# Turned aggregation in two column halves, picked sources kept in PSUM, and a new order of work on ScalarE and VectorE, in a graph network layer

### Which function is being tuned?

```python
msg_in = concat([x[src], x[dst], edge_attr])          # 128 + 128 + 64 columns
messages = silu(msg_in @ W1 + b1) @ W2 + b2
aggregated = segment_sum(messages, dst) / clip(count, 1)
gate_in = concat([x, aggregated])
gate, transform = sigmoid(gate_in @ Wg + bg), tanh(gate_in @ Wt + bt)
updated = gate * x + (1 - gate) * transform
out = layernorm(x + layernorm(updated) * gamma + beta)
```

### Which lines change?

The aggregation is turned: the one-hot is now the stationary operand with 64 columns and the edge rows stream past it, with even tiles in the lower and odd tiles in the upper half of the output's partitions. ScalarE copies the two halves to SBUF (`keep_sums`), and one more matmul adds and turns them (`shift_sums`). The row of source numbers, loaded once for both picked slots, is copied by ScalarE into a free part of a PSUM bank, from which VectorE reads it. The node products of a block move into the next iteration, and ScalarE and VectorE get new orders.

```diff
-        srcb = [sb(f"srcb{q}", [P, P], U16) for q in range(NQ)]
+        srcb = sb("srcb", [P, NQ * P], U16)
+        psrcb = pna[:, KEPT:KEPT + NQ * P // 2]
...
+            def keep_sums(i, j):
+                act.wait_ge(agg_done, i * NG + (j + 1))
+                if not (first(i) and j < SUMS):
+                    act.wait_ge(shift_done, i * NG + (j + 1 - SUMS))
+                nc.scalar.activation(sums[j % SUMS][:, :], pagg[j % SUMS][:, 0:D], ACT.Copy).then_inc(sums_kept, 1)
+
+            def keep_sources(i):
+                act.wait_ge(srcb_in, i * 16 - 16 * (OPENING - 1))
...
+                nc.scalar.activation(psrcb, srcb[:, :].bitcast(F32), ACT.Copy).then_inc(srcb_kept, 1)
...
+                    if near(i, j, -1):
+                        keep_sums(*near(i, j, -1))
...
+                    if j == 0 and near(i, j, 3) and not first(near(i, j, 3)[0]):
+                        onehot_T(*near(i, j, 3))
+                    if j == 1 and closed(i, 1) is not None:
+                        stage_tanh(*in_turn(closed(i, 1)))
+                    if j == 1 and near(i, j, NG) and is_picked(*near(i, j, NG)):
+                        keep_sources(near(i, j, NG)[0])
                     silu(i, j)
...
                 for c in range(GT):
-                    nc.tensor.matmul(pagg[j % SUMS][:, 0:WIN], lhsT=h[:, j, c, :], rhs=onehot[:, j, c, :],
-                                     start=(c == 0), stop=(c == GT - 1))
+                    half_of = (c % 2) * WIN
+                    nc.tensor.matmul(pagg[j % SUMS][half_of:half_of + WIN, 0:D], lhsT=onehot[:, j, c, :],
+                                     rhs=h[:, j, c, :], start=(c < 2), stop=(c >= 2))
...
+            def shift_sums(i, j):
+                pe.wait_ge(sums_kept, i * NG + (j + 1))
+                nc.tensor.matmul(pagg[j % SUMS][:, D:D + WIN], lhsT=sums[j % SUMS][:, :], rhs=pair[:, :],
+                                 start=True, stop=True).then_inc(shift_done, 1)
...
                     if near(i, j, -1):
                         agg_products(*near(i, j, -1))
...
                     if j == 0 and closed(i, 1) is not None:
+                        node_x(*in_turn(closed(i, 1)))
+                        node_bias(*in_turn(closed(i, 1)))
+                    if near(i, j, 2) and not first(near(i, j, 2)[0]):
+                        pre_products(*near(i, j, 2))
...
+                    if near(i, j, -1):
+                        shift_sums(*near(i, j, -1))
...
                     if near(i, j, 1) and is_picked(*near(i, j, 1)):
-                        picked_rows((j + 1) % NG, HALF, NB).then_inc(pre_done, 1)
-                    if near(i, j, 2) and not first(near(i, j, 2)[0]):
-                        pre_products(*near(i, j, 2))
+                        picked_rows((j + 1) % NG, HALF, NB).then_inc(pre_done[(j + 1) % NG], 1)
+                    if near(i, j, 2) and is_picked(*near(i, j, 2)):
+                        open_picks(*near(i, j, 2))
...
+                row = psrcb[:, q * P // 2:(q + 1) * P // 2].bitcast(U16)
+                for b0 in range(lo, hi, SPAN):
                     pk = nc.vector.tensor_tensor(pick[q][:, b0:b0 + SPAN, :],
-                                                 srcb[q][:, :].rearrange("p (a e) -> p a e", a=1)
+                                                 row.rearrange("p (a e) -> p a e", a=1)
...
             def add_window(i, j, base):
-                dve.wait_ge(agg_done, i * NG + (j + 1))
+                dve.wait_ge(shift_done, i * NG + (j + 1))
```

More of the change, by code:

```diff
@@ L34 @@
 OPENING = 2
+AWAY = 4096
+KEPT = 384
 FEW = 2
@@ L135, in gnn_kernel @@
         ident16 = sb("ident16", [P, P], F16)
+        pair = sb("pair", [P, WIN])
+        sums = [sb(f"sums{r}", [P, D]) for r in range(SUMS)]
         dstb = sb("dstb", [P, NG, GT * P], I32)
@@ L201, in gnn_kernel @@
         pflag = pagg[1]
-        pfold = pna
+        pfold = pnx
+        psrcb = pna[:, KEPT:KEPT + NQ * P // 2]
         px = [pnx, pre[0]]
@@ L245, in gnn_kernel @@
         src16_out = sem("src16_out")
-        srcb_in = [sem(f"srcb_in{q}") for q in range(NQ)]
+        srcb_in = sem("srcb_in")
+        srcb_kept = sem("srcb_kept")
         part_ready = [sem(f"part_ready{k}") for k in range(PIECES)]
@@ L258, in gnn_kernel @@
         oh_ready = sem("oh_ready")
-        pre_done = sem("pre_done")
+        pre_done = [sem(f"pre_done{j}") for j in range(NG)]
         sum_done = sem("sum_done")
@@ L263, in gnn_kernel @@
         agg_done = sem("agg_done")
+        sums_kept = sem("sums_kept")
+        pair_ready = sem("pair_ready")
+        shift_done = sem("shift_done")
         added = sem("added")
@@ L415, in _, with load_sources @@
             sp.dma_start(src16_d, src16[:, :]).then_inc(src16_out, 16)
-            def load_sources(i, j):
-                q = PICKED.index(j)
+            def load_sources(i):
                 if not (isinstance(i, int) and i == OPENING):
                     take_waits(sp)
-                    sp.wait_ge(pick_ready[q], i - OPENING)
-                sp.dma_start(srcb[q][:, :],
-                             src16_d[bass.ds(i, 1), q * P:(q + 1) * P].to_broadcast([P, P])).then_inc(srcb_in[q], 16)
+                    sp.wait_ge(srcb_kept, i - OPENING)
+                sp.dma_start(srcb[:, :], src16_d[bass.ds(i, 1), :].to_broadcast([P, NQ * P])).then_inc(srcb_in, 16)
             def block_load(b, s=0):
@@ L437, in body @@
                     if not first(i):
-                        sp.wait_ge(pre_done, i * NG + (j - NG + 1))
-                    if is_picked(i, j + 1):
-                        load_sources(i, j + 1)
+                        sp.wait_ge(pre_done[j], i)
+                    if j == 0 and is_picked(i, PICKED[0]):
+                        load_sources(i)
                     base = load_base(sp, i, j)
@@ L634, in next_idx @@
                                      ACT.Copy).then_inc(idx_ready, 1)
+            def keep_sums(i, j):
[5 more added lines that the diff above has]
+                act.wait_ge(srcb_in, i * 16 - 16 * (OPENING - 1))
+                if isinstance(i, int) and i == OPENING:
+                    act.wait_ge(rowsT_ready, NG)
+                else:
+                    take_waits(act)
+                    for q in range(NQ):
+                        act.wait_ge(pick_ready[q], i - OPENING)
+                nc.scalar.activation(psrcb, srcb[:, :].bitcast(F32), ACT.Copy).then_inc(srcb_kept, 1)
             def silu(i, j):
                 if first(i):
-                    act.wait_ge(pre_done, j + 1)
+                    act.wait_ge(pre_done[j], 1)
                 else:
@@ L657, in body @@
                         break
-                    silu(i, j)
+                    if j == 0 and near(i, j, 3) and not first(near(i, j, 3)[0]):
[4 more added lines that the diff above has]
+                        keep_sources(near(i, j, NG)[0])
+                    silu(i, j)
+                    if first(i) and j == NG - 1:
+                        next_idx(1, 0)
+                    if j == 0 and closed(i, 1) is not None:
+                        stage_xg(*in_turn(closed(i, 1)))
+                    if j > 0 and near(i, j, 3) and not first(near(i, j, 3)[0]):
+                        onehot_T(*near(i, j, 3))
                     if j == CLOSE and closed(i) is not None:
@@ L661, in body @@
                         stage_copy(*in_turn(closed(i)))
[L662 to L669, removed]
                     if j == 1 and closed(i, 3) is not None:
@@ L683, in _ @@
                 run_iterations(act, body, {1: halve, 2: keep_fold})
+                keep_sums(FINAL, NG - 1)
                 act.wait_ge(added, ITERS * NG)
@@ L754, in node_x @@
             def node_x(b, s, m):
+                if first(m):
+                    pe.wait_ge(fold_ready, 2)
                 pe.wait_ge(blk_in[s], m * 32 + 32)
@@ L788, in pre_products, with open_picks @@
                                           rhs=win[:, j, :], start=True, stop=not (c == PC and is_picked(i, j)))
[L789 to L796, removed]
+                if not is_picked(i, j):
+                    mm.then_inc(pre_done[j], 1)
+            def open_picks(i, j):
+                if isinstance(i, int) and i == OPENING:
+                    for k in range(PIECES):
+                        pe.wait_ge(part_ready[k], 1)
+                pe.wait_ge(pick_ready[PICKED.index(j)], i - (OPENING - 1))
+                picked_rows(j, 0, HALF)
             def picked_rows(j, lo, hi):
@@ L831, in first_products @@
                                           rhs=win[:, j, :], start=False, stop=(c == GT - 1))
-                mm.then_inc(pre_done, 1)
+                mm.then_inc(pre_done[j], 1)
             def agg_products(i, j):
@@ L840, in agg_products @@
                 for c in range(GT):
-                    nc.tensor.matmul(pagg[j % SUMS][:, 0:WIN], lhsT=h[:, j, c, :], rhs=onehot[:, j, c, :],
-                                     start=(c == 0), stop=(c == GT - 1))
```

(90 more changed lines are left out.)

### What does the profiler show before the change?

How to read it: one execution, slowest core, us unless ns; L and a number is a source line. 1 busy time by engine, 2 the same in 40 slices (tenths; PEclk the granted TensorE clock), 3 DMA queues, 4 the chain that set the end, 5 groups by cost and what they waited for, 6 DMA issues and landing times.

```text
span 503.1 us, 18251 instructions
## 1 busy us (share of the span) xinstructions
PE 469.7 (93%) x5553; PEld 442.2 (88%) x5554; DVE 397.3 (79%) x1266; ACT 277.8 (55%) x702; POOL 365.6 (73%) x381
## 2 busy tenths in 40 slices
PE   5868899999999999999999999999999999999960
PEld 5757699999999999999999999999999999999940
DVE  8774566978888788888888888888888888888774
ACT  2546656546565655645655565564564556556620
POOL 5777777777777777777777677777777777777741
PEclk9999899999999999999999999999999999999995
DMA  7965544545444455454545445545445544654510
GB/s 223 302 191 148 160 128 124 140 124 134 130 136 123 122 143 135 125 141 123 134 127 139 114 122 143 140 115 148 121 138 128 136 120 125 143 140 115 142 43 14
DMA packets 64151, 67.92 MB, mean 135 GB/s; under 512 B 19590, under 2 KB 44125, under 8 KB 64125
## 3 DMA queue, kind: packets, MB, share of 16 engines
q1 hardware_dynamic: 46877, 39.91, 27.7%
q0 software_dynamic: 11840, 24.27, 20.0%
q10 hardware_dynamic: 5408, 3.42, 2.6%
HBM read 62.66 MB, written 4.89 MB: 134 GB/s over the span
## 4 chain that ended last, share of the span: by engine, by line
PE 84%; DMA 5%; SPq 4%; DVE 3%; issue 2%; POOL 1%; ACT 0%; DVEq 0%; POOLq 0%
PE pre L802 38%; PE pre L787 19%; PE pagg L841 17%; PE pna L777 3%; PE pagg L844 2%; DMA w1d<-in_W 2%; PE pnx L759 2%; DMA win<-pdst_d 1%; DMA src_d<-src 1%; POOL gath L508 1%; PE pre L729 1%; SPq L402 1%; SPq L446 1%; SPq L379 1%; DMA gath<-psrc_d,idx 1%
## 5 line engine op out<-in xcount | busy, mean ns | idle before, releaser
L508 POOL DMA_INDIRECT gath<-psrc_d,idx x354 | 346.3, 978 | 112.6 <-issue 95.7
L802 PE MATMUL pre<-parts,pick 128*128 128x128 bf16 x3450 | 207.9, 220 | 0.0
L802 PEld LDWEIGHTS pre<-parts,pick 128*128 128x128 bf16 x3450 | 198.5, 98 | 4.6
L642 ACT ACTIVATE h<-pre 128x512 f32<-128x512 f32 x104 | 61.6, 592 | 167.6 <-DVE pre L1153 161.1
L787 PE MATMUL pre<-win,lhs 128*128 128x128 f32 x800 | 114.3, 287 | 4.4 <-issue 2.7
L841 PE MATMUL pagg<-onehot,h 128*128 128x64 f32 x832 | 108.2, 273 | 2.5 <-DVE onehot L1146 1.1
L841 PEld LDWEIGHTS pagg<-onehot,h 128*128 128x128 f32 x832 | 101.1, 192 | 7.3 <-issue 5.2
L787 PEld LDWEIGHTS pre<-win,lhs 128*128 128x128 f32 x800 | 97.9, 193 | 6.8 <-issue 2.9
L1161 DVE TENSOR_TENSOR pick<-srcb,node_ids 128x640 bf16<-128x640 uint16 x230 | 97.0, 488 | 0.9 <-DMA srcb<-src_d 0.2
L624 ACT ACTIVATE lhs<-dstb,base_col 64x512 f32<-64x512 int32 x104 | 73.4, 706 | 6.7 <-DMA lhs<-in_efT 6.0
L1153 DVE TENSOR_TENSOR pre<-pre,gath 128x512 f32<-128x512 f32 x100 | 63.2, 632 | 15.0 <-issue 8.2
(11 more groups left out here) (145 smaller groups left out, 331.0 us busy)
## 6 DMA issues: line engine op xcount, KB each, us to landing
dstb<-in_dst_flat SPq DMA_DIRECT2D x100, 128.0 KB
lhs<-in_efT SPq DMA_DIRECT2D x100, 128.0 KB
gath<-psrc_d,idx POOLq DMA_INDIRECT x354
win<-pdst_d SPq DMA_DIRECT2D x104, 32.0 KB
xT_blk<-in_xT SPq DMA_DIRECT2D x25, 64.0 KB
x_all<-in_x SPq DMA_DIRECT2D x25, 64.0 KB
xT_all<-in_xT SPq DMA_DIRECT2D x6, 256.0 KB, 7.4
srcb<-src_d SPq DMA_DIRECT2D x46, 32.0 KB
```

The costliest lines, as they stand in the source:

```text
L508: nc.gpsimd.indirect_dma_start(out=gath[:, j, c, :], out_offset=None, in_=psrc_d, in_offset=bass.IndirectOffsetOnAxis(ap=idx[:, j, c:c + 1 ...
L642: nc.scalar.activation(h[:, j, :, :], pre[j][:, :].rearrange("p (c f) -> p c f", f=D), ACT.Silu).then_inc(h_ready, 1)
L802: mm = nc.tensor.matmul(pre[j][:, PC * D:(PC + 1) * D], lhsT=pick[PICKED.index(j)][:, b, :], rhs=parts[:, k, b, :], start=False, stop=(b = ...
```

### How long did it take before?

| what | value |
|---|---|
| median of 3 runs | 503.26 us (501.46 to 509.14) |
| the profiled execution | 505.06 us, span 503.1 us |
| PE, busy share | 93% |
| PEld (weight loads) | 88% |
| DVE | 79% |
| ACT | 55% |
| POOL | 73% |
| mean granted TensorE clock | 0.986 of full speed |

### What happened to the run time?

New time over old: 0.9876, so faster.

| | before | after |
|---|---|---|
| median of 19 runs each | 505.44 us (501.46 to 510.59) | 498.46 us (496.78 to 501.23) |
| ratio to before | | 0.9876 (0.985 to 0.9902) |
| span of the profiled execution | 503.1 us | 495.2 us |
| gathers, mean and sum of 354 | 978 ns, 346.3 us | 950 ns, 336.4 us |
| mean iteration, iterations 2 to 23 | 17.97 us | 17.55 us |

By the ratio the kernel became 1.24% faster. The medians differ by 7.0 us, the two profiled spans by 7.9 us; ratios leave out executions in a slower state of the chip, so a ratio here is not quite the quotient of two medians. The forecast was 14 us. The measured 498.46 us lies inside the range of 478 to 506 us, but within 2% of the time before, to which the forecast gave a chance of 0.30, against 0.58 for faster by over 2%. The median of before had been 503.26 us of three runs; 19 runs put it at 505.44 us.

A forecast was written before the change was run, and what follows sets the result against it. TensorE without gaps and nearly full GpSimd were taken to bound the kernel; GpSimd would then set the pace. From 503 us, 12.5 us in the loop and 1.5 us at the end gave 489 us, 8 times in 10 between 478 and 506.

The forecast's parts named there:

- Both engines must get faster: Steady loop: TensorE has no gap (18.06 us an iteration) and GpSimd is nearly as full (14 gathers make 18.2 us).
- The gathers collide with the picks, and a source in PSUM ends it: GpSimd: gathers during picks take 1.22 us against a mean of 0.978; a PSUM source perhaps brings the mean to 0.95 us.
- 0.55 us an iteration over 23 iterations: Loop: GpSimd then sets the pace, saving 0.55 us over about 23 iterations, -12.5 us.
- GpSimd floor of 17.5 us: Loop after the change: 14 gathers of perhaps 0.95 us, with 0.30 us of issue each, take 17.5 us.
- 1.5 us won at the end: End of the kernel: the shorter order there gives perhaps 1.5 us more.
- TensorE's net, forecast at 0.8 us an iteration: TensorE's loop: turned weight loads minus the shift's two added loads save about 0.2 us a group, giving 17.3 us an iteration.
- GpSimd sets the pace after the change: Loop: GpSimd's 14 gathers at 17.5 us outlast TensorE's iteration of 17.3 us.
- ScalarE's copy, forecast at 0.3 us and hidden: Between aggregation and shift: ScalarE's copy of about 0.3 us hides behind the products standing there.
- The strongest other way, column halves that don't overlap: Aggregation: groups stay near 0.85 us, shift adds 0.24 us, time about 520 us; chance of slower by over 2% 0.12.

### Why the prediction had the sign right and the size wrong

**The main cause.** The kernel gained 1.24% because two engines that were nearly equally full became shorter together: GpSimd's 354 gathers from 978 to 950 ns (9.9 us in all), and TensorE's iteration from 17.97 to 17.55 us (9.4 us over 22). Neither part alone made the kernel faster. With the source row read from SBUF again and all else of the change kept, the kernel took 508.09 us, a ratio to before of 1.0056. With the old aggregation and the source row in PSUM it took 512.38 us, a ratio of 1.0135, and with neither part, so that only the new orders of work were left, 512.67 us (1.0153). The profiled executions show where each lost it (us):

| | iteration 2 starts | 22 iterations | iteration 24 to the last addition of gathered rows | from there to the end |
|---|---|---|---|---|
| before | 68.2 | 395.4 | 22.4 | 17.0 |
| the change | 67.1 | 386.0 | 22.9 | 19.1 |
| row in SBUF again | 67.5 | 389.5 | 28.2 | 19.2 |
| old aggregation | 73.2 | 394.2 | 24.1 | 20.6 |
| both undone | 70.6 | 394.2 | 24.3 | 20.6 |

In the kernel before and in the changed one the chain of waits from 70 to 455 us is TensorE alone; with the row in SBUF again TensorE has less than half of it (the rest is VectorE, ScalarE and issue), and the lead of the gathers on the additions that use them shrank in the loop from about 8.6 to 5.6 us. TensorE then came to iteration 24 6.6 us earlier than in the kernel before, but the stretch behind it, whose chain runs through gathers, took 5.7 us longer. With the old aggregation the gathers were short (953 ns), but the 22 iterations took as long as with both parts undone, and GpSimd idled 11 us longer. The 512.38 and 512.67 us also hold a lower granted clock ahead of the loop (0.83 and 0.86 from 25 to 75 us, against 0.97 before the change) and at the end, so only the column of the 22 iterations compares the parts cleanly: 1.2 us are won by the orders alone, no more with the PSUM source added, 5.9 us with the turned aggregation added (of which the end takes 5.7 us back), and 9.4 us with both. The gain itself did not come from the clock, whose mean was 0.977 in the profiled execution of the changed kernel and 0.986 in that of before.

**Both engines must get faster: right.** The forecast said that TensorE had no gap and that GpSimd, at 1.30 us a gather, was nearly as full. The runs with one part undone show just that.

**The gathers collide with the picks, and a source in PSUM ends it: right, also in size.** Forecast was a mean of about 0.95 us; it is 0.950 us. Between 70 and 460 us the gathers that overlap a pick by more than 0.05 us average 1.021 us before the change (103 of them), 0.946 us after it (104), and 1.016 us with nothing undone but the row's place (128); one of the latter took 1.69 us. On 103 gathers that is 7.8 us of the 9.9 us; the gathers beside no pick fell from 0.957 to 0.947 us, and why stays open. The Trainium skill, SBUF — State Buffer, section Who interferes with whom, states that a VectorE instruction with two SBUF inputs contends with a GpSimd instruction that reads SBUF. The traces agree: with one input of the picks moved to PSUM, 0.075 us a gather went away.

**The step that failed first: 0.55 us an iteration over 23 iterations.** The forecast took the difference between one TensorE iteration of 18.06 us and a GpSimd floor of 17.5 us, that is 12.5 us in all. But 28 ns on 354 gathers are 9.9 us, and the last gather did end 9.96 us earlier. With the same 0.30 us of issue that the floor of 17.5 us counts, 14 gathers had taken 17.9 us before the change, so a floor after the change was set against a single iteration of TensorE before it. That iteration of 18.06 us was one of the longest; the mean of 22 was 17.97 us. This term was 2.6 us too large.

**The step that failed next: 1.5 us won at the end.** The forecast put this on the shorter order, without a row to show it. Instead 2.1 us were lost behind the last addition of gathered rows (19.1 us against 17.0 us). VectorE's new order accounts for little of it: with the old order back, the time stayed at 498.03 us, because the last addition then came 1.6 us later behind the last gather, and the tail behind it became 2.2 us shorter. The chain of the new end runs through ScalarE's copy and the shift matmul, which stand between an aggregation and the addition of its window. But the run with both parts undone, which has neither, lost 3.6 us there, at a lower granted clock (0.83 from 440 us on, against 0.92 before the change and 0.89 after it). So what took the 2.1 us stays open. These two steps, 2.6 and 3.6 us, make up the difference between the 14 us forecast and the 7.9 us between the two profiled spans; the medians differ by 7.0 us.

**TensorE's net, forecast at 0.8 us an iteration: too large.** In one iteration of each kernel (from 241.96 us before, 242.05 us after), the four aggregation groups fell from 3.67 us (1.10, 0.84, 0.89, 0.84) to 2.36 us (4 x 0.59, where 0.49 had been forecast), so 1.31 us were won. The shift cost 4 x 0.17 = 0.68 us, less than the 0.96 us forecast. Not foreseen was that two of the four groups of products, 0.95 us where they followed picks, take 1.09 us now that they follow the aggregation: 0.28 us. With 0.18 us won on picks and node products and their waits, the sum is about the 0.55 us between 18.06 and 17.51 us.

**GpSimd sets the pace after the change: not by the chain, and that the iteration came out near 17.5 us was in part luck.** The forecast had TensorE at 17.3 us an iteration and GpSimd at 17.5 us. TensorE itself took 17.55 us in the mean of 22, as much as 14 gathers at 1.25 us. The chain of the changed kernel from 70 to 455 us is TensorE alone, so by this chain a GpSimd faster still would not have shortened the loop. ScalarE's copy, forecast at 0.3 us and hidden, took 0.274 us and is not on that chain.

**The strongest other way, column halves that don't overlap: did not happen.** A group of 0.59 us is far below the 0.84 to 1.10 us of the old form. The Trainium skill, TensorEngine Tiling (Array Packing), section Key Properties, states that different tiles can load weights and multiply in parallel; the trace agrees: in the group from 241.97 us the weight loads start in pairs 0.007 us apart, where before the change they started one by one, 0.112 us apart, and eight of them took 0.42 us instead of 0.97 us.

### What carries over to other kernels?

When two engines are within some per cent of each other, shorten both in one step and measure each alone only to understand: here each alone brought nothing, and the pair 1.24%. Work out a saving on the engine that ends last by its own count and mean (354 x 28 ns), not by the distance between two engines' periods in one iteration. Where a VectorE instruction has two inputs in SBUF beside GpSimd's gathers, moving one of them to PSUM can be worth it for GpSimd's sake, though the instruction itself gets no faster (486 and 483 ns here).

### What was not expected of the hardware?

- After the aggregation in column halves, the next weight load (the counts, from partitions 64 to 127) starts 0.17 us late. Over 100 to 440 us of the changed kernel that is 13.4 us for 78 loads; the matmuls of the group run on meanwhile, so how much of it costs time is not shown (weight loads by line; busy, mean ns; idle before and its releaser):

```profile
L882 PEld LDWEIGHTS pagg<-ident,cnt_use 64*128 64x128 f16 x78 | 7.2, 93 | 13.4 <-issue 13.4
```

- The place of the source numbers that the picks read (128 x 128 of 16 bits for a slot), SBUF or PSUM, changed the whole kernel's time by 1.8% (ratios of 1.0056 and 0.9876), while the instructions that read it took 486 and 483 ns.
- With the old aggregation and the new orders, iteration 2 started 2.4 to 5.0 us later than before the change, with a granted clock of 0.83 to 0.86 between 25 and 75 us, where the kernel before had 0.97 (means over the window, between the levels of 1.2 and 2.4 GHz). The orders alone don't lower it: the changed kernel, with the same orders and the turned aggregation, had 0.93, and with the row in SBUF again 0.97. In the run with the old aggregation and the row in PSUM, TensorE's busy share was 0.79 from 35 to 50 us, at 0.99, and its clock fell to 0.50 in the next 15 us; the kernel before had 0.81 at 1.00, and then 0.89. So what brought it down is not shown.
